# From the scan's second phase on, GpSimd makes every third drive product in place of every sixth

## The edit

From step 17 on GpSimd makes the drive product of every third step (17, 20, 23, ..., 47); up to step 16 the choice is as it was (5, 11). The fetch of a row of B waits for the drive before it, and is issued in the iteration three steps after that drive's own number, for the next step that GpSimd drives.

```diff
         def by_pool(at):
-            return at % 6 == 5
+            return at % 3 == 2 if at > S else at % 6 == 5
 
         def pool_drives(at):
-            return (at + 1) // 6
+            return sum(by_pool(i) for i in range(at + 1))
...
             def broadcast_b(at):
-                if at >= 6:
-                    sp.wait_ge(pool_driven, pool_drives(at - 6))
+                if pool_drives(at) > 1:
+                    sp.wait_ge(pool_driven, pool_drives(at) - 1)
                 broadcast_row(b_wide_sb, 2 * S * (at // S) + at % S, b_ready)
...
                 broadcast_c(at)
...
-                if by_pool(at - RING) and at - RING + 6 < STEPS:
-                    broadcast_b(at - RING + 6)
+                if by_pool(at - RING) and pool_drives(at - RING) < pool_drives(STEPS - 1):
+                    broadcast_b(min(i for i in range(at - RING + 1, STEPS) if by_pool(i)))
```

## What the kernel has to compute

```python
xc = conv(x_branch) + conv_b
u  = silu(xc)
dt = softplus(u @ dt_w.T + dt_b)
Bv, Cv = u @ B_w.T, u @ C_w.T              # 16 states
A  = -exp(A_log)
dA  = exp(dt[..., None] * A)
dBu = dt[..., None] * Bv[:, :, None, :] * u[..., None]
def step(h, ins):                          # along the 384 positions
    dA_t, dBu_t, C_t = ins
    h = dA_t * h + dBu_t
    return h, einsum('bdn,bn->bd', h, C_t)
```

## The kernel as it stood

| what | before |
|---|---|
| time, median of 3 (range) | 416.64 us (415.29 to 423.23) |
| the profiled execution's own time | 421.85 us |
| its span, granted TensorE clock (mean) | 420.0 us, 0.956 |
| busy over the span: PE, DVE, ACT, POOL | 88%, 68%, 49%, 57% |
| 180 to 190 us: PE, DVE, ACT, POOL busy | 9.45, 9.86, 6.42, 6.94 us of 10 |
| same stretch: DMA share, rate | 0.71, 221 GB/s |
| GpSimd's additions of the attention (L704) | two of 1.00 us in each of two phases |

### One profiled run, no edit

One profiled execution on the slowest core, in us unless ns is written; L12 is line 12 of the kernel. 1 busy time (PEld: TensorE's weight loads), 2 busy tenths in 40 slices (PEclk: granted clock), 3 DMA queues, 4 the chain that ended last, 5 costly groups with the idle time before them and its releaser, 6 DMA issues.

```text
span 420.0 us, 7194 instructions
## 1 busy us (share of the span) xinstructions
PE 370.9 (88%) x2279; PEld 279.3 (66%) x2279; DVE 286.4 (68%) x559; ACT 207.1 (49%) x532; POOL 237.5 (57%) x172
## 2 busy tenths in 40 slices
PE   4999989979898996688977899999999999999970
PEld 3574746645465564345634488799999999999960
DVE  4613646998979998999999697664465544566500
ACT  1245638675871547574468114134554345454340
POOL 5877740473834883777766203446665665765521
PEclk9968989999998999999989998799999999999995
DMA  7400002435343887669874551513223233233224
GB/s 206 90 8 12 8 5 74 121 120 146 102 121 93 244 243 220 177 211 272 274 246 142 172 226 39 161 21 51 46 39 51 42 41 52 39 47 44 33 28 122
DMA packets 37147, 46.10 MB, mean 110 GB/s; under 512 B 8513, under 2 KB 26114, under 8 KB 36546
## 3 DMA queue, kind: packets, MB, share of 16 engines
q1 hardware_dynamic: 29122, 38.74, 30.7%
q0 software_dynamic: 7328, 6.79, 11.0%
q10 hardware_dynamic: 672, 0.27, 0.2%
HBM read 39.89 MB, written 7.06 MB: 112 GB/s over the span
## 4 chain that ended last, share of the span: by engine, by line
PE 58%; DVE 18%; POOL 6%; ACT 5%; DMA 5%; issue 4%; SPq 2%; POOLq 0%; DVEq 0%; ACTq 0%
PE ps L1234 14%; PE ps L1210 11%; DVE w_all L1877 7%; PE ps L1221 6%; DVE ps L1869 4%; PE ps L964 4%; PE ps L1034 3%; POOL w_all L718 3%; POOL w_all L659 3%; PE ps L1082 2%; PE ps L1196 2%; PE ps L1036 1%; DMA w_all<-bc_dram 1%; DVE y_cm L1822 1%; DMA b_wide_sb<-bc_dram 1%
## 5 line engine op out<-in xcount | busy, mean ns | idle before, releaser
L718 POOL TENSOR_TENSOR w_all<-w_all 128x768 f32<-128x768 f32 x47 | 79.2, 1688 | 72.6 <-DVE w_all L1877 33.0
L752 POOL DMA_INDIRECT sum_dram<-dtu_cm,tok_row x31 | 54.2, 1747 | 50.5 <-DMA sum_dram<-dtu_cm,tok_row 22.2
L1877 DVE TENSOR_TENSOR_SCAN w_all<-decay,ps 128x780 f32<-128x780 f32 x40 | 71.1, 1779 | 1.4
L1034 PE MATMUL ps<-w_all,cst 128*128 128x512 f32 x96 | 54.0, 645 | 16.6 <-POOL w_all L718 16.5
L2121 DVE COPY y_cm<-w_all 128x1158 f32 x15 | 12.8, 856 | 50.1 <-ACT z_cm L1635 49.3
L732 POOL DMA_INDIRECT dt_cm<-x_dram,tok_in x31 | 33.7, 1086 | 15.3 <-issue 8.8
L1649 ACT ACTIVATE dtu_cm<-ps,gate_q 128x192 f32<-128x192 f32 x31 | 13.1, 421 | 59.1 <-PE ps L1234 50.2
L1869 DVE TENSOR_TENSOR ps<-dtu_cm,ps 128x768 f32<-128x768 f32 x40 | 38.0, 950 | 5.0 <-PE ps L1015 4.0
L964 PE MATMUL ps<-cst 128*128 128x256 f32 x126 | 33.4, 423 | 6.2 <-DMA cst<-in_cst 6.2
L659 POOL DMA_INDIRECT w_all<-pix_rows,gidx x32 | 32.1, 1004 | 9.8 <-issue 9.8
L1635 ACT ACTIVATE u_cm<-ps,x_cm 128x128 f32<-128x128 f32 x96 | 26.6, 376 | 19.0 <-PE ps L1221 11.0
(11 more groups left out here) (280 smaller groups left out, 743.0 us busy)
## 6 DMA issues: line engine op xcount, KB each, us to landing
w_all<-bc_dram SPq DMA_DIRECT2D x48, 256.0 KB, 3.4
w_all<-bc_dram SPq DMA_DIRECT2D x96, 64.0 KB, 3.6
w_all<-in_w_all SPq DMA_DIRECT2D x20, 289.0 KB, 4.3
w_all<-in_w_all SPq DMA_DIRECT2D x3, 1156.0 KB, 8.9
b_wide_sb<-bc_dram SPq DMA_DIRECT2D x8, 256.0 KB, 3.7
sum_dram<-h_tok SPq DMA_DIRECT2D x3, 384.0 KB, 4.8
out<-sum_dram SPq DMA_DIRECT2D x4, 288.0 KB, 3.7
b_wide_sb<-bc_dram SPq DMA_DIRECT2D x16, 64.0 KB, 3.6
```

The lines of the kernel that those rows point to most:

```text
L718: nc.gpsimd.tensor_tensor(segments(hcs[at % 2]), inner(states[at % 2]), segments(c_sb[at % RING]), ALU.mult).then_inc(hc_rdy, 1)
L752: pool.indirect_dma_start(sum_dram, bass.IndirectOffsetOnAxis(ap=tok_row[:, i:i + 1].bitcast(U32), axis=0), y_out[:, i % NX, :], None, com ...
L1034: nc.tensor.matmul(sums[:, 0:4 * P], ident, hcs[at % 2][:, 0:4 * P], start=False, stop=at % S == S - 1, skip_group_check=True)
L1877: v.tensor_tensor_scan(states[p], fade, drive, 0.0, ALU.mult, ALU.add).then_inc(scanned, 1)
```

## Timing with the edit

Run time went up by 17.0%.

| what | before | after |
|---|---|---|
| time, median (range), 6 runs each | 418.28 us (415.29 to 423.23) | 489.04 us (487.10 to 492.32) |
| ratio, 95% interval | | 1.170 (1.166 to 1.174) |
| span of the profiled execution | 420.0 us | 485.3 us |
| end of step 17's C product to end of the last scan | 91.6 us | 157.1 us |
| last scan's end to the end | 185.8 us | 189.5 us |

Medians and ranges in this document are of all runs, ratios of those in the faster of two states in which a kernel's executions come (so a ratio is not the quotient of the medians beside it), and the profiled execution of before, 421.85 us, was in the slower one.

What follows compares the result with a forecast made beforehand. GpSimd's late B fetches were to bound the scan: nine loops of 13.6 us, a last of 11.9 and GpSimd's additions made 139.8 us against 91.6, costing 48 us; forecast 464 us, 451 to 477.

Steps and rivals of the forecast that it cites:

- the ten fetches: Steps 20 to 47: SyncE fetches each B row for GpSimd's next drive, so GpSimd stands through the whole fetch, ten times.
- five products of 0.94 us on VectorE: Drive products of steps 20, 26, 32, 38, 44 taken from VectorE: 4.7 us saved if nothing else moved.
- the loop of three steps: Scan after step 17: B wait 6.6, drive 1.81, C product 1.69, scan 1.78, C product 1.69: 13.6 us.
- the sum: Forecast's addition from step 17's C product: nine loops 122.1 us, last one 11.9, GpSimd's additions; 139.8 us in all.
- GpSimd's additions: GpSimd's own additions within the loops: the shift, 1.8 us, and the attention's, twice 2.0 us.
- The wait for B: From the C product of step t-3 to the B row's landing, before each GpSimd drive: 6.6 us.
- the forecast's 139.8: Forecast us from the end of step 17's C product to the last scan's end, where before it was 91.6.

## Afterwards

### Why the prediction was wrong in its size

The main cause of the measured outcome: from step 20 on SyncE issues the fetch of the row of B only when GpSimd has ended the product after which it needs that row, so GpSimd, and behind it the scan, stands still ten times, 73.4 us in all; the stretch from step 17's C product to the last scan grew from 91.6 to 157.1 us. With a second buffer and the fetch three steps earlier, and every third product still on GpSimd, the kernel took 421.2 us against 419.3 before, no difference that can be told (ratio 0.999); the kernel of before with nothing changed but that from step 23 on it fetches the row three steps later took 459.4 us.

- That the ten fetches have no lead and hold up GpSimd and the scans: this held. The Trainium skill, DMA: Bandwidth & Descriptors, section "Anatomy of one DMA — SWDGE (gpsimd) path", says that a DMA engine waits on no semaphore and that any wait is made by the issuing sequencer before it dispatches. The trace agrees for SyncE: in the loop of steps 32 to 35 the C row's issue starts at 218.83 us, 0.02 us after the end of the product it waited for, and the B row's at 220.33 us, behind it.
- That five products of 0.94 us on VectorE are worth 4.7 us if nothing else moves: this did not come out. With the fetches early again they gave nothing that can be told (ratio 0.999, 0.993 to 1.005). VectorE was busy 4.1 us less in the stretch, which itself became 1.1 us shorter (91.6 to 90.5), and waited more for ScalarE and GpSimd.
- The size failed: 464 us was forecast, at most 477, and it is 489.04. The step that failed is the loop of three steps put at 13.6 us. Nine loops take 144.0 us in the trace (drive of step 20 at 146.41 us to that of step 47 at 290.44), where the sum had 127.9 with GpSimd's additions. The wait for B was put too small, and a wait for TensorE at nothing. The two make up the 17.3 us by which the stretch, 157.1 us, exceeds the forecast's 139.8.
- The wait for B was put at 6.6 us, from the one fetch of before that followed such a product, with the median landing of all, 3.7 us. It was 7.3 us in the mean of ten, 7.4 us in all over the sum. The delay from the product to the B row's issue was not the error (1.6 us in the mean, 1.7 in the sum). From issue to drive it took 5.7 us where the sum had 4.9. With the experts' loads out of the scan it took 5.1 (one execution), so the loads beside the fetch are the larger part of that.
- The wait for TensorE was missing. A C product has two buffers, so that of step t waits for the sum of step t-2, 1.5 us in eight loops, 11.9 us in all. The sum had 5.3 us from a drive's start to the start of the third C product behind it (drive, C product, scan) and the trace has 6.6, so the wait's net price is 1.3 us in eight loops. In the ninth, that of step 26, GpSimd's additions fell into the wait, and the loop was 0.35 us shorter than the sum had it, its wait for B aside. That makes 10.0 us.
- The sums that it waits for run at the lower clock: after a standstill with nothing to sum the granted clock is 0.50, and two matmuls take 2.07 us in place of 1.02, the whole sum 2.9 in place of 1.45. At the full clock it would have ended before the scan beside it (an estimate: 214.02 + 1.45 = 215.5 us against 215.97), and GpSimd would not have waited for it. The Trainium skill, TensorE: Matmul & The Clock Gate, section "What's actually happening", says that the throttled state is the default and activity lifts it. The granted clock agrees: 0.50 from 214 to 216 us, behind the standstill, and 1.00 from 218 us on.
- What a term costs is not what its removal gives back. With a third buffer for the C products alone the 11.9 us went, and the stretch stayed at 157.0 us: the waits for B grew by 8.5 us, 4.8 of them as SyncE was still issuing C rows and loads when the product ended, 3.7 as the transfer took longer. With the experts' loads out of the scan the stretch fell to 151.2 us, and with both to 145.5. Of the 5.7 us left above the forecast's 139.8, the waits for B are 4.2 (7.0 us in the mean and not 6.6), and 1.5 lie between the drives and the third C products behind them (5.4 to 5.6 us in most loops and not 5.3).
- Nothing behind the scan was expected to change, but 189.5 us followed the last scan in place of 185.8. Of the 3.7 us, 2.1 lie before the first fetch of tokens, where the last sums run at the lower clock and VectorE waits for them (1.2 and 2.9 us in place of 0 and 1.9). The other 1.6 us are open. They need not come from the standstill: in the kernel with two buffers and early fetches, which has none, 189.6 us follow the last scan. The rest of the 25 us between 464 and 489.04, some 4 us, is spread between executions as far as can be told: the sum started from 416.64 us, a median of three runs, where that of six is 418.28, and the profiled execution of the changed kernel took 487.1 us.
- That more products on GpSimd would slow it or VectorE was not claimed, and did not happen: 1686 ns for a C product in place of 1688, 1778 for a scan in place of 1779.

### What to carry to other kernels

When work moves to another engine more often, look at what feeds it: with one buffer, the interval between two uses is the lead of the fetch, and halving the interval can take all of it. Follow every wait of the issuing queue by step numbers: if it ends with the very instruction behind which the data are needed, the whole way of the fetch (the queue's own issues ahead of it, its issue, the transfer) is paid at every use. For its price take fetches that went out in the same crowd as those to come, and ask which buffers' waits and which clock the engines behind it meet once the pipeline stands still between bursts.

### What the runs showed of the hardware that was not expected

- A broadcast row costs SyncE 1.5 to 1.7 us to issue (0.33 to 0.58 us and 1.09 us for the two halves), so that three C rows, a B row and two loads fill 7.4 us of a loop (4 x 1.55 + 2 x 0.6). When a third buffer let GpSimd end its C products earlier, the B row left 2.1 us behind them in place of 1.6: the queue's own issuing ate part of the gain.
- Issuing the B row before the C row and its wait, with no other change, gave 24 us of 489.
- The same sum of a C product takes 1.45 us at the full granted clock (217.92 to 219.37 us in the trace of the changed kernel) and 2.9 us at the lower one (214.02 to 216.94 us), in a kernel in which no operation on TensorE had been touched.
